# Fp4 feed-forward layers: residual through TensorE and ScalarE, LayerNorm by statistics instructions, one VectorE step less per quantisation

**Profile.** One profiled execution on the slowest core, in us unless ns is written; L12 is line 12 of the kernel. 1 busy time (PEld: TensorE's weight loads), 2 busy tenths in 40 slices (PEclk: granted clock), 3 DMA queues, 4 the chain that ended last, 5 costly groups with the idle time before them and its releaser, 6 DMA issues. The chain is left out here.

```text
span 1787.7 us, 21759 instructions
## 1 busy us (share of the span) xinstructions
PE 1195.9 (67%) x6598; PEld 955.6 (53%) x6598; DVE 1239.1 (69%) x2452; ACT 791.2 (44%) x1588; POOL 877.6 (49%) x756
## 2 busy tenths in 40 slices
PE   3619993068787878886449990056647799965664
PEld 2517883056666666665438870034433688853443
DVE  4726773577787777755527764489955899947994
ACT  3408884445555455443248874133335122113331
POOL 3743765243333333314727663046531888934563
PEclk9999997578878788775579995578868899986887
DMA  5874773100000000000257743000000011110001
GB/s 149 270 247 163 247 246 108 36 1 1 0 0 0 0 0 0 0 1 23 95 183 248 247 160 106 12 0 0 1 8 1 0 24 23 24 24 0 0 1 47
DMA packets 75309, 120.59 MB, mean 67 GB/s; under 512 B 28784, under 2 KB 52192, under 8 KB 68320
## 3 DMA queue, kind: packets, MB, share of 16 engines
q1 hardware_dynamic: 63168, 98.93, 17.2%
q0 software_dynamic: 9984, 20.73, 3.3%
q10 hardware_dynamic: 2080, 0.02, 0.1%
HBM read 79.79 MB, written 39.85 MB: 67 GB/s over the span
## 5 line engine op out<-in xcount | busy, mean ns | idle before, releaser
L815 POOL DMA_INDIRECT moe_z<-moe_arena x184 | 203.6, 1107 | 150.2 <-DVE moe_arena L790 107.5
L783 DVE TENSOR_TENSOR moe_rounded<-moe_arena,moe_rounded 128x512 fp32r<-128x512 f32 x184 | 130.0, 706 | 62.2 <-ACT moe_arena L751 56.0
L628 POOL DMA_INDIRECT moe_xg<-moe_arena,route_idx x128 | 124.2, 970 | 63.6 <-issue 37.2
L1585 POOL TENSOR_TENSOR ssm_l_aul<-ssm_upto,ssm_l_al 128x1024 fp32r<-128x1024 f32 x32 | 89.3, 2808 | 96.5 <-DVE ssm_l_al L1463 96.5
L2135 POOL TENSOR_TENSOR attn_v<-attn_e,attn_qkvw 128x1024 f32<-128x1024 f32 x64 | 112.3, 1787 | 27.4 <-PE attn_sum L2163 14.2
L751 ACT ACTIVATE moe_arena<-moe_banks,moe_w 128x512 f32<-128x512 f32 x184 | 125.2, 683 | 0.0
L1746 PE MATMUL fp_g_ps<-fp_wg,fp_xqt 128*128 128x352 f32 x128 | 71.7, 652 | 66.0 <-DVE fp_h L1871 54.4
L2163 PE MATMUL attn_sum<-attn_v,const_ident 128*128 128x256 f32 x512 | 115.2, 381 | 0.7
L750 ACT ACTIVATE moe_rounded<-moe_banks,moe_w 128x512 fp32r<-128x512 f32 x138 | 95.2, 690 | 41.6 <-PE moe_banks L703 27.9
L2163 PEld LDWEIGHTS attn_sum<-attn_v,const_ident 128*128 128x128 f32 x512 | 95.6, 190 | 15.7 <-POOL attn_v L2135 3.7
L1348 ACT ACTIVATE ssm_l_w<-ssm_l_d 128x512 f32<-128x512 f32 x96 | 57.4, 598 | 85.0 <-PE ssm_l_d L1217 60.8
(11 more groups left out here) (332 smaller groups left out, 3976.5 us busy)
## 6 DMA issues: line engine op xcount, KB each, us to landing
moe_w<-moe_wpack SPq DMA_DIRECT2D x46, 1032.0 KB, 5.2
moe_arena<-moe_xg SPq DMA_DIRECT2D x46, 264.0 KB, 4.7
moe_wpack<-moe_rounded SPq DMA_DIRECT2D x8, 1024.0 KB, 4.8
moe_arena<-moe_z SPq DMA_DIRECT2D x16, 512.0 KB, 3.8
moe_xg<-moe_arena SPq DMA_DIRECT2D x24, 264.0 KB, 5.0
moe_arena<-in_L_ffn_w_dram SPq DMA_DIRECT2D x16, 256.0 KB, 5.7
moe_z<-moe_arena POOLq DMA_INDIRECT x184, 3.5
moe_xg<-moe_arena,route_idx POOLq DMA_INDIRECT x128
```

Source lines behind the costliest of these rows:

```text
L628: nc.gpsimd.indirect_dma_start(m.xg[:, :], bass.IndirectOffsetOnAxis(ap=idx[:, j, i:i + 1], axis=0), rows[:, j, i, :], None).then_inc(m.sc ...
L783: nc.vector.tensor_tensor(hl[:, i, :], h[:, i, :], hh[:, i, :].bitcast(FP32), ALU.subtract).then_inc(m.hl_ready, 1)
L815: nc.gpsimd.indirect_dma_start(m.z[:, :], bass.IndirectOffsetOnAxis(ap=xb[:, b % XBUFS, i, D:D + 1].bitcast(INT32), axis=0), orow[:, b % O ...
L1585: nc.gpsimd.tensor_tensor(aul[:, t, :, :], m.upto[:, :].unsqueeze(1).broadcast_to([P, HEADS, P]), al[:, t, :].bitcast(FP32).unsqueeze(2).b ...
```

**Old kernel.**

| what | before |
|---|---|
| time, median of 3 | 1789.48 us (1786.13 to 1790.49) |
| the profiled execution | 1789.43 us, span 1787.7 us |
| VectorE busy, whole span | 1239.1 us (69%) |
| TensorE busy, whole span | 1195.9 us (67%) |
| GpSimd busy, whole span | 877.6 us (49%) |
| ScalarE busy, whole span | 791.2 us (44%) |
| fp4 layers in the span | about 1152 to 1310 us and 1604 to 1778 us |
| start of the hidden quantisation in three chunks that follow each other | 1688.80, 1707.98, 1726.97 us |

**Computes.**

```python
def fp4_quant_dequant(x):                 # blocks of 16 along the last dim
    scale = jnp.max(jnp.abs(xb), axis=-1, keepdims=True) / 6.0
    scale = jnp.maximum(scale, jnp.float32(1e-12))
    xn = xb / scale
    idx = jnp.searchsorted(_MID, jnp.abs(xn))
    q = _GRID[idx] * jnp.sign(xn) * scale
...
    gate = fp4_linear(x, w_gate)          # x: 4096 rows of 128; w_gate, w_up: 352 x 128
    y = fp4_linear(x, w_up)
    h = jax.nn.silu(gate) * y
    return fp4_linear(h, w_down)          # each fp4_linear quantises its input and its weights
...
x = x + 0.5 * _L1_ffn_ref(_layernorm(x, axis=-1), ...)
x = x + _L1_attn_ref(_layernorm(x, axis=-1), ...)
x = x + 0.5 * _L1_ffn_ref(_layernorm(x, axis=-1), ...)
```

**Patch.** The centred tiles `xc`, the squares on ScalarE and the pass with `negmean` are gone. VectorE takes statistics of each tile with `bn_stats` and `bn_aggr`, and computes `shift = -mean * rstd` behind the first hidden product; ScalarE then normalises straight from x, with scale and bias. The residual is a matmul of the identity with x into the same accumulation as the down product (the 0.5 sits in the down weights now), and ScalarE copies the sum to x. In the quantisation the factor `BELOW` is folded into the constants of the step ahead of the reciprocal; GpSimd gets the true scale back with one small product for x and one for h.

```diff
@@ fp4_setup
+                nc.vector.memset(m.below[:, :], BELOW)
-                    nc.vector.tensor_copy(m.wd[0:n, j, :], tp[0:n, 2, j * P:(j + 1) * P])
+                    nc.vector.tensor_scalar(m.wd[0:n, j, :], tp[0:n, 2, j * P:(j + 1) * P], 0.5, None, ALU.mult)
@@ fp4_layer, tensor: down(c)
+                            nc.tensor.matmul(o_ps[:, t - 1:t, :], k.ident[:, :], k.x[:, ds(CT * c + t - 1, 1), :], start=True, stop=False)
                             for j in range(IK):
                                 last = nc.tensor.matmul(o_ps[:, t - 1, :], hqt[0:n, (t - 1) % 2, j, :], m.wd[0:n, j, :],
-                                                        start=j == 0, stop=j == IK - 1)
+                                                        start=False, stop=j == IK - 1)
@@ scalar
-                def squares(c):
-                    act.wait_ge(q.xc_ready, base + c + 1)
-                    for t in range(CT):
-                        last = nc.scalar.activation(sq[:, t, :], xc[:, t, :], ACT.Square, accum_out=ss[:, t:t + 1])
-                    last.then_inc(q.sq_ready, 1)
                 def normalised(c):
-                    act.wait_ge(q.rstd_ready, base + c + 1)
+                    act.wait_ge(q.shift_ready, base + c + 1)
+                    act.wait_ge(q.xs_ready, base + c)
                     for t in range(CT):
-                        last = nc.scalar.activation(xn[:, t, :], xc[:, t, :], ACT.Copy, scale=rstd[:, t:t + 1])
+                        last = nc.scalar.activation(xn[:, t:t + 1, :], k.x[:, ds(CT * c + t, 1), :], ACT.Identity,
+                                                    scale=rstd[:, t:t + 1], bias=shift[:, t:t + 1])
                     last.then_inc(q.xn_ready, 1)
+                def store_x(c):
+                    act.wait_ge(q.o_psum, base + c + 1)
+                    nc.scalar.activation(k.x[:, ds(CT * c, CT), :], o_ps[:, :, :], ACT.Copy).then_inc(q.x_done, 1)
...
                     if not first:
                         copy_ht(c - 1)
-                    if normalise:
-                        squares(c + 2)
                     if not last:
                         copy_xt(c + 1, 1 - u)
+                    if not first:
+                        store_x(c - 1)
@@ vector
-                    ch.link(nc.vector.tensor_scalar(scale, amax, 1.0 / 6.0, SCALE_MIN, ALU.mult, ALU.max))
-                    ch.link(nc.vector.reciprocal(inv, scale))
-                    ch.link(nc.vector.tensor_scalar(inv, inv, BELOW, None, ALU.mult))
+                    ch.link(nc.vector.tensor_scalar(wide, amax, 1.0 / 6.0 / BELOW, SCALE_MIN / BELOW, ALU.mult, ALU.max))
+                    ch.link(nc.vector.reciprocal(inv, wide))
...
                 def stats(c):
-                    ch = Chain(dve, q.stats, 2 * (base + c))
-                    ch.link(nc.vector.tensor_reduce(tot[:, :], x_tiles(c), AX.X, ALU.add))
-                    ch.link(nc.vector.tensor_scalar(negmean[:, :], tot[:, :], -1.0 / D, None, ALU.mult))
-                    nc.vector.tensor_tensor(xc[:, :, :], x_tiles(c), negmean[:, :].unsqueeze(2).broadcast_to(over), ALU.add)\
-                        .then_inc(q.xc_ready, 1)
+                    for t in range(CT):
+                        nc.vector.bn_stats(stat[:, t, :], k.x[:, ds(CT * c + t, 1), :].rearrange("p t d -> p (t d)")).then_inc(q.stats, 1)
+                def mean_and_variance(c, u):
+                    for t in range(CT):
+                        last = nc.vector.bn_aggr(mv[:, u, t, :], stat[:, t, :])
+                    last.then_inc(q.stats, 1)
+                def shifted(c, u):
+                    dve.wait_ge(q.rstd_ready, base + c + 1)
+                    nc.vector.scalar_tensor_tensor(shift[:, :], mv[:, u, :, 0], -1.0, rstd[:, :], ALU.mult, ALU.mult).then_inc(q.shift_ready, 1)
...
-                def residual(c):
-                    dve.wait_ge(q.o_psum, base + c + 1)
-                    tiles = x_tiles(c)
-                    nc.vector.scalar_tensor_tensor(tiles, o_ps[:, :, :], 0.5, tiles, ALU.mult, ALU.add).then_inc(q.x_done, 1)
                 def chunk(c, u, first=False, normalise=True, last=False):
                     hidden(c, 0)
+                    if not last:
+                        shifted(c + 1, 1 - u)
                     hidden(c, 1)
                     if not last:
                         quantise_x(c + 1)
+                    if normalise:
+                        stats(c + 2)
                     hidden(c, 2)
                     if normalise:
-                        stats(c + 2)
+                        stats_done(c + 2)
                     hidden(c, 3)
-                    quantise_h(c, (lambda: variance(c + 2)) if normalise else None)
-                    if not first:
-                        residual(c - 1)
+                    if normalise:
+                        mean_and_variance(c + 2, u)
+                    quantise_h(c, (lambda: variance(c + 2, u)) if normalise else None)
@@ gpsimd
                 def scale_x(c):
+                    pool.wait_ge(q.xscale, 6 * (base + c) + 2)
+                    nc.gpsimd.tensor_tensor(xscale[:, :], xwide[:, :], m.below[:, 0:xnb], ALU.mult).then_inc(q.xs_ready, 1)
...
                 def scale_h(c, t, first):
                     if t == 0:
+                        pool.wait_ge(q.hscale, 6 * (base + c) + 2)
+                        nc.gpsimd.tensor_tensor(hscale[:, :], hwide[:, :], m.below[:, :], ALU.mult).then_inc(q.hs_ready, 1)
```

More of the change, by code:

```diff
@@ L1636, in fp4_setup @@
     m.neghalf = sb("neghalf", [P, CT])
+    m.below = sb("below", [P, CT * H_BLOCKS])
     q = Names()
     sems = semaphores(nc, "fp4")
-    q.stats, q.xc_ready, q.sq_ready, q.var_ready = sems("stats xc_ready sq_ready var_ready")
+    q.stats, q.shift_ready, q.var_ready, q.xs_ready, q.hs_ready = sems("stats shift_ready var_ready xs_ready hs_ready")
     q.rstd_ready, q.xn_ready, q.xscale, q.xt_ready, q.xq_own = sems("rstd_ready xn_ready xscale xt_ready xq_own")
@@ L1708, in fp4_layer @@
         sb, ps = stage_tools(nc, ctx, f"fp4_{layer}")
-        tot, negmean, ss, var, rstd = (sb(n, [P, CT]) for n in ("tot", "negmean", "ss", "var", "rstd"))
-        xc, sq, xn, xt, xr, xq = (sb(n, [P, CT, D]) for n in ("xc", "sq", "xn", "xt", "xr", "xq"))
+        stat, mv = sb("stat", [P, CT, 6]), sb("mv", [P, 2, CT, 2])
+        var, rstd, shift = (sb(n, [P, CT]) for n in ("var", "rstd", "shift"))
+        xn, xt, xr, xq = (sb(n, [P, CT, D]) for n in ("xn", "xt", "xr", "xq"))
         xnb = CT * GU_BLOCKS
-        xamax, xscale, xinv = (sb(n, [P, xnb]) for n in ("xamax", "xscale", "xinv"))
+        xamax, xwide, xscale, xinv = (sb(n, [P, xnb]) for n in ("xamax", "xwide", "xscale", "xinv"))
         xqt = sb("xqt", [P, 2, CW])
@@ L1715, in fp4_layer @@
         hnb = CT * H_BLOCKS
-        hamax, hscale, hinv = (sb(n, [P, hnb]) for n in ("hamax", "hscale", "hinv"))
+        hamax, hwide, hscale, hinv = (sb(n, [P, hnb]) for n in ("hamax", "hwide", "hscale", "hinv"))
         hqt = sb("hqt", [P, 2, IK, P])
@@ L1782, in _, with normalised @@
             def _(act):
-                def squares(c):
-                    act.wait_ge(q.xc_ready, base + c + 1)
+                def normalised(c):
+                    act.wait_ge(q.shift_ready, base + c + 1)
+                    act.wait_ge(q.xs_ready, base + c)
                     for t in range(CT):
-                        last = nc.scalar.activation(sq[:, t, :], xc[:, t, :], ACT.Square, accum_out=ss[:, t:t + 1])
-                    last.then_inc(q.sq_ready, 1)
-                def normalised(c):
-                    act.wait_ge(q.rstd_ready, base + c + 1)
-                    for t in range(CT):
-                        last = nc.scalar.activation(xn[:, t, :], xc[:, t, :], ACT.Copy, scale=rstd[:, t:t + 1])
+                        last = nc.scalar.activation(xn[:, t:t + 1, :], k.x[:, ds(CT * c + t, 1), :], ACT.Identity,
+                                                    scale=rstd[:, t:t + 1], bias=shift[:, t:t + 1])
                     last.then_inc(q.xn_ready, 1)
+                def store_x(c):
+                    act.wait_ge(q.o_psum, base + c + 1)
+                    nc.scalar.activation(k.x[:, ds(CT * c, CT), :], o_ps[:, :, :], ACT.Copy).then_inc(q.x_done, 1)
                 def copy_xt(c, u):
@@ L1822, in _ @@
                     nc.scalar.sem_inc(q.ht_copied, 2)
-                squares(0)
                 normalised(0)
-                squares(1)
                 copy_xt(0, 0)
@@ L1828, in _, with quotient @@
                 copy_ht(CHUNKS - 1)
+                store_x(CHUNKS - 1)
             @block.vector
             def _(dve):
[L1832 to L1837, removed]
+                def quotient(ch, src, quot, rounder, amax, wide, inv, nb, between=None):
                     blocks = lambda x: x.rearrange("p (n q) -> p n q", q=QB)
                     ch.link(nc.vector.tensor_reduce(amax, blocks(src), AX.X, ALU.max, apply_absolute_value=True))
```

(60 more changed lines are left out.)

**Effect.** The edit saved 0.51% of the run time.

| | before | after |
|---|---|---|
| time, median of 6 runs each | 1788.97 us (1786.13 to 1790.49) | 1778.16 us (1775.29 to 1782.08) |
| ratio after / before | | 0.9949, 95% interval 0.9929 to 0.9970 |
| the profiled execution, span | 1789.43 us, 1787.7 us | 1775.29 us, 1772.9 us |
| VectorE busy | 1239.1 us | 1207.5 us |
| start of an fp4 layer to its first hidden maximum, two layers | 26.56 and 27.13 us | 25.16 and 25.11 us |

The change is faster by 10.8 us, 0.5%. The fp4 rows add up to it: -1.40 - 2.02 - 4.07 - 4.07 + 0.32 is -11.2 us (the end of the first layer, 0.2 us longer, isn't in the sum). The two profiled spans differ by more, 14.8 us, since single executions also differ where nothing was changed: the first fp4 layer began 6.1 us earlier in the execution after.

The account below looks back on a forecast made before the run. VectorE, without idle time in steady fp4 chunks (19.0 us each), was taken as the bound. Gains of 0.7 us per steady chunk made 6 us per layer, 12 in two, less 1.5 for addresses: 1779 us, range 1773 to 1786.

Parts of the forecast that it names:

- 0.7 us per steady chunk: Steady fp4 chunk: 0.55 us from the mean plus 0.24 from h's factor, minus 0.1 for the later x quantisation.
- 6 us per layer: Each fp4 layer: five steady chunks 3.5 us, first chunk 0.7, last two 0.7, start about 1.2, minus 0.2 for the end.
- VectorE bounds the steady chunk, and what leaves it counts: Steady fp4 chunks: VectorE has no idle time, so work leaving it shortens the chunk unless a new wait replaces it.
- Statistics instructions cost 0.79 and 0.36 us where the old passes took 1.68, gain 0.55 us: Mean on VectorE: four statistics instructions, 0.79 us, and four aggregations, at most 0.36, replace three passes; about 0.55 us back.
- The new wait: ScalarE normalises only after VectorE's shift, so the maximum over x starts about 2.3 us after hidden quantisation, previously 1.46.
- The x quantisation ends 0.1 us later all the same: Steady chunk: 0.87 us lost before the maximum over x, but less work against GpSimd's rescaling, so only 0.1 us later.
- The factor: 0.24 us in the hidden quantisation: Factor behind the reciprocal leaves VectorE for h: 0.24 us per chunk, estimated from its uncontended size.
- The start of a layer 1.2 us shorter, the end 0.2 us longer: Each fp4 layer: start gains about 1.2 us without squares between mean and variance; extra matmul at the end costs 0.2.
- 1.5 us off for addresses: Whole kernel: 1.5 us subtracted from the 12 us gain for addresses computed per tile.
- The way to be slower: Addresses before ScalarE's four tiles and a contended shift add over 1.2 us per chunk: about 1796 us; slower, chance 0.06.

**Why the prediction was right.**

The forecast was 1779 us, 10 us faster; measured were 1778.16 us, 10.8 us faster. The forecast of 0.7 us per steady chunk met 0.79 us, that of 6 us per layer about 5.5.

**The main cause.** The kernel got faster because VectorE, which goes from instruction to instruction without a gap in the steady fp4 chunks before the change, got less to do behind the x quantisation: in the mean of chunks 1 to 4 the piece with mean and variance fell from 2.65 to 1.92 us per chunk and the hidden quantisation from 8.10 to 7.93 us, and the start of a layer got 1.4 to 2.0 us shorter without the squares. What was changed ahead of the end of the x quantisation cancelled out: residual and factor went, a shift of 0.67 us and a wait of 1.3 to 1.6 us came, and the x quantisation ended 8.45 us after the hidden one where it had ended at 8.35. Time saved there does count: with the shift moved early, and nothing else, the x quantisation ended at 6.56 us.

How much counts there is set by GpSimd: VectorE's passes take turns with the eight products per chunk that rescale the hidden values, so that an earlier or later start shows mostly in whole gaps. Taking four of GpSimd's products out, with VectorE's program unchanged, brought the passes from 0.97, 0.89, 1.04 and 1.16 us to 0.69, 0.43, 0.43 and 0.69 us and the chunk from 18.30 to 16.34 us (one run).

Step by step:

- *VectorE bounds the steady chunk, and what leaves it counts.* Right for what lies behind the x quantisation, wrong as a general rule: with the residual alone put back on VectorE the period stayed at 18.29 us, because the shift behind it then took 0.15 us and not 0.67, and the maximum over x started only 0.08 us later.
- *Statistics instructions cost 0.79 and 0.36 us where the old passes took 1.68, gain 0.55 us.* The durations taken from the earlier stage held (0.78 for four statistics; 0.29 for the aggregations to the next start). The gain was 0.73 us: the aggregations took less than their bound, and they start 0.43 us after the last hidden product, where the hidden maximum started 0.54 us after it before the change.
- *The new wait: maximum over x at 2.3 us.* The mechanism was right, the size off: 2.82 us in one chunk, 2.94 in the mean of four. The mis-sized term is the shift, put at 0.2 us: it starts inside a GpSimd product and took 0.67 us, 0.60 to the next start.
- *The x quantisation ends 0.1 us later all the same.* Right: 0.10 us later in the mean of four chunks, and up to 0.4 us later in a single one. The forecast took it from less overlap with GpSimd; the runs show something stricter, gaps between products. That the error of 0.5 us in the shift did not show in the period was luck: the later passes still fell into nearly the same gaps.
- *The factor: 0.24 us in the hidden quantisation.* 0.17 us: its last pass got longer, 1.72 us for 1.63, behind GpSimd's new small product.
- *The start of a layer 1.2 us shorter, the end 0.2 us longer.* The start got 1.40 and 2.02 us shorter; the ends got 0.2 and 0.3 us longer, less than the two layers of one kernel can differ by (18.41 and 19.71 us with the shift moved early).
- *1.5 us off for addresses.* Not seen: the four tiles on ScalarE took 1.65 us, as in the earlier stage where the same instruction was read.
- *The way to be slower, a longer wait through addresses and a contended shift.* The shift was contended, by 0.5 us; the addresses added nothing, so the bound of 1.2 us was not reached. Shift and wait together did eat what residual and factor gave back in the piece they stand in.

The parts don't add up. With the factor's instruction put back the kernel took 1783.95 us, so this part was worth about half of the gain as the last one; alone, added to the kernel before, it shortened the chunk by 0.16 us, because the x quantisation then ended 0.75 us earlier but the old step with the negative mean met GpSimd's subtraction and took 1.04 us instead of 0.32. The statistics instructions have no such step. But with the old mean and variance put back and residual and factor left as changed, the chunk took 17.50 us, less than the 18.30 of the whole change, because the wait for the shift was gone, and the kernel took 1773.23 us. So the statistics instructions save time in their own piece and lose more of it through the wait that they bring. The change works, but it is held back by where its shift stands: with the shift ahead of the last hidden pass the period was 17.16 us and the kernel took 1765.49 us.

What stays open: the medians of the kernel with the residual put back and of the whole change differ by 4.5 us with overlapping intervals; from first to last hidden maximum their fp4 layers are equally long in the traces, and no run shows whether the rest is more than noise.

**What to carry to other kernels.**

Before adding up the instructions that leave an engine, look at which of them stand ahead of a stretch that another engine paces: there a saving counts mostly when it moves the next pass into an earlier gap, and a new wait can hide what was saved, as here, until it is taken away. A stretch is paced in this way when instructions of two engines end in alternation and the same instruction is short elsewhere in the trace, here 0.43 us against 1.04. A tiny instruction on a chain (128x4) should be placed where it meets no long instruction of the other engine, since it waits until that one ends.

**What the runs showed of the hardware.**

- A 128x4 instruction on VectorE took 0.15 us where it started as a GpSimd product ended and 0.67 us where it started inside one (the shift). A 128x4 multiplication took 0.17 us with GpSimd idle, at the start of a layer, and 0.32 and 1.04 us where it started late and early in a GpSimd product.
- Statistics instructions on VectorE were not lengthened by GpSimd: four of 128x128 took 0.86 us in the fp4 chunk, 0.87 us in the earlier stage. The maximum over x took 0.67 to 0.69 us in all of these traces, with GpSimd at work or idle.
- A VectorE pass that waits for a GpSimd product ends 0.28 us behind it where it takes 0.43 us alone, and 0.54 where it takes 0.69: about 0.15 us of it is done under the wait.
